# A decoder layer: how the reciprocals of the self-attention sums reach their place

## What was changed

The reciprocals of a batch go to one tile `a_r` of 128 x 32, of which 16 columns are used and the rest is set to zero once, by GpSimd. VectorE transposes it in 32x32 blocks (`sa_rT`). The DMA queue writes its 16 useful rows of each block to DRAM with four stores (`so_store`), waits for them, and reads them back with four loads (`so_load`), each of which gives 32 partitions the same 512 numbers. The steps `so_rd` of TensorE and ScalarE and the wide copies on VectorE are gone, and the bank that `so_rd` filled leaves the ring. The lists of all engines are in a new order; the diff of those is left out but for VectorE's first lines.

```diff
@@ -374,8 +370,8 @@
         a_m = {u: sb(f"a_m{u}", [P, 4, KC, P if u == "A" else T]) for u in MASKED_BY_VECTOR}
         a_p = sb("a_p", [P, KC, 4, 3, P])
         a_sum = sb("a_sum", [P, TT, KC, 4])
-        a_r = sb("a_r", [P, TT, KC, 4])
-        a_rb = sb("a_rb", [P, TT, KC, 4, L])
+        a_r = sb("a_r", [P, L])
+        a_rT = sb("a_rT", [P, L])
         a_rd = sb("a_rd", [P, KC, T])
         a_y = sb("a_y", [P, KC, T])
...
+        st_r = sem("st_r")
+        ld_rd = sem("ld_rd")
...
+        recips = [nc.dram_tensor(f"recips{i}", (TT * HS, P), F32).ap() for i in range(B)]
+
+            @element
+            def so_store(i):
+
+                sp.wait_ge(*sa.after("dve", "rT", i))
+                for a in range(Q4):
+                    sp.dma_start(recips[i][0:TT * HS, a * L:(a + 1) * L], a_rT[a * L:a * L + TT * HS, :]).then_inc(st_r, 16)
+
+            @element
+            def so_load(i):
+
+                sp.wait_ge(st_r, 16 * Q4 * (i + 1))
+                for c in range(KC):
+                    sp.wait_ge(*so.after("dve", f"y{c}", i - 1))
+                for r in range(Q4):
+                    sp.dma_start(a_rd[r * L:(r + 1) * L, :, :].rearrange("p c q -> p (c q)"),
+                                 recips[i][4 * r:4 * (r + 1), :].rearrange("(o j) q -> o (j q)", o=1).to_broadcast([L, KC * T])).then_inc(ld_rd, 16)
...
-        sa.invA.0 sa.wideA.0 sa.invB.0 sa.wideB.0 sa.mxA.1 sa.mxB.1 so.y1.0 pro.v6.0 sp.stat0.3 sp.stat1.3 sp.aggr0.3
-        sp.aggr1.3 so.y0.0 so.resid.0 pro.v3.0 xp.stat0.0 xp.stat1.0 xp.aggr0.0 xp.aggr1.0 pro.v4.0 sa.mkA.2
...
+        sp.stat0.3 sp.stat1.3 sp.aggr0.3 sp.aggr1.3 sa.invA.0 sa.mkA.1 sa.rT.0 sa.mxA.1 sa.mxB.1 pro.v6.0 so.y0.0
+        so.y1.0 sp.stat0.4 sp.stat1.4 sp.aggr0.4 sp.aggr1.4 so.resid.0 xp.stat0.0 xp.stat1.0 xp.aggr0.0 xp.aggr1.0
...
             f2_store(0, 0)
+            so_store(5)
+            so_load(5)
             f2_store(0, 1)
             f2_store(1, 1)
+            so_store(6)
+            so_load(6)
             f2_store(1, 0)
+            so_store(7)
+            so_load(7)
...
+            def pro_ar():
+                nc.gpsimd.memset(a_r[:, :], 0.0).then_inc(pro.sem["pool"], 1)
...
-            @element
-            def so_rd(i):
-                for c in range(KC):
-                    act.wait_ge(*so.after("dve", f"y{c}", i - 1))
-                copied(so, "so", "rd", i, flat(a_rd))
...
-                dve.wait_ge(*so.after("pe", "rd", i - 1))
-                nc.vector.reciprocal(a_r[:, qt, :, :], a_sum[:, qt, :, :]).then_inc(sa.sem["dve"], 1)
-                dve.wait_ge(*sa.after("dve", f"inv{u}", i))
-                nc.vector.tensor_copy(a_rb[:, qt, :, :, :], a_r[:, qt, :, :].unsqueeze(3).to_broadcast([P, KC, 4, L])).then_inc(sa.sem["dve"], 1)
+                dve.wait_ge(*sa.after("dve", "rT", i - 1))
+                if i == 0:
+                    dve.wait_ge(*pro.after("pool", "ar", 0))
+                nc.vector.reciprocal(a_r[:, 0:TT * HS].rearrange("p (r c t) -> p t c r", r=4, c=KC)[:, qt], a_sum[:, qt, :, :]).then_inc(sa.sem["dve"], 1)
+
+            @element
+            def sa_rT(i):
+
+                for u in ("A", "B"):
+                    dve.wait_ge(*sa.after("dve", f"inv{u}", i))
+                if i >= 1:
+                    dve.wait_ge(st_r, 16 * Q4 * i)
+                nc.vector.transpose(a_rT[:, :], a_r[:, :]).then_inc(sa.sem["dve"], 1)
...
             def so_y(i, c):
                 dve.wait_ge(*so.after("pe", f"pv{c}", i))
-                dve.wait_ge(*so.after("act", "rd", i))
+                dve.wait_ge(ld_rd, 16 * Q4 * (i + 1))
                 dve.wait_ge(*so.after("pe", "wo", i - 1))
                 nc.vector.tensor_tensor(a_y[:, c, :], bank("so", f"pv{c}", i)[:, 0:T], a_rd[:, c, :], op=ALU.mult).then_inc(so.sem["dve"], 1)
...
-            def so_rd(i):
-
-                free("so", "rd", i)
-                for u in ("A", "B"):
-                    pe.wait_ge(*sa.after("dve", f"wide{u}", i))
-                for c in range(KC):
-                    for qt in range(TT):
-                        last = nc.tensor.transpose(bank("so", "rd", i)[:, c * T + qt * P:c * T + (qt + 1) * P], a_rb[:, qt, c, :, :].rearrange("p r l -> p (r l)"), ident[:, :])
-                last.then_inc(so.sem["pe"], 1)
-
```

More of the change, by code:

```diff
@@ L521, in _ @@
             sp.dma_start(fb2_s[:, :, :], fb2.to_broadcast([P, TT * D]).rearrange("p (t d) -> p t d", t=TT)).then_inc(ld_fb, 16)
+            so_store(0)
+            so_load(0)
+            so_store(1)
+            so_load(1)
+            so_store(2)
+            so_load(2)
+            so_store(3)
+            so_load(3)
+            so_store(4)
+            so_load(4)
             f2_store(0, 0)
+            so_store(5)
+            so_load(5)
             f2_store(0, 1)
             f2_store(1, 1)
+            so_store(6)
+            so_load(6)
             f2_store(1, 0)
+            so_store(7)
+            so_load(7)
             f2_store(2, 0)
+            f2_store(2, 1)
             f2_store(3, 0)
-            f2_store(2, 1)
             f2_store(3, 1)
             f2_store(4, 0)
+            f2_store(4, 1)
             f2_store(5, 0)
-            f2_store(4, 1)
             f2_store(5, 1)
@@ L738, in _ @@
             xp_rstd(0)
+            sp_rstd(4)
             xp_norm(0)
-            sp_rstd(4)
             sp_norm(4)
+            sp_rstd(5)
+            xp_b2(0)
             xs_split(0, 0)
@@ L754, in _ @@
             xp_norm(2)
-            xp_b2(1)
-            f1_quant(0, 1)
-            f1_quant(0, 0)
-            f1_scale(0, 1)
-            xs_split(2, 0)
-            xp_b2(2)
+            f1_quant(0, 0)
+            pro_t1()
+            f1_quant(0, 1)
+            xs_split(2, 0)
+            sp_rstd(6)
+            xs_split(2, 1)
+            pro_t2()
+            f1_scale(0, 1)
+            xp_b2(1)
             f1_scale(0, 0)
-            xs_split(2, 1)
+            f1_b2(0)
             sp_norm(6)
-            pro_t2()
@@ L765, in _ @@
-            f1_b2(0)
             f1_quant(1, 0)
             f1_quant(1, 1)
-            f1_scale(1, 0)
             xp_rstd(3)
             xp_norm(3)
-            f1_scale(1, 1)
-            xp_b2(3)
-            f1_b2(1)
-            f2_rms(0, 1)
+            f1_scale(1, 0)
             f2_rms(0, 0)
             f2_quant(0, 0)
+            f2_rms(0, 1)
+            xp_b2(2)
+            f1_scale(1, 1)
+            f2_scale(0, 0)
+            f2_quant(0, 1)
             xp_rstd(4)
+            xp_norm(4)
@@ L778, in _ @@
+            f2_scale(0, 1)
             sp_rstd(7)
-            f2_quant(0, 1)
-            xp_norm(4)
+            sp_norm(7)
             xs_split(3, 0)
-            f2_scale(0, 0)
+            f1_b2(1)
             xs_split(3, 1)
-            sp_norm(7)
+            f1_quant(2, 0)
             xs_split(4, 0)
-            f2_scale(0, 1)
-            f1_quant(2, 0)
-            xp_b2(4)
+            xs_split(4, 1)
+            f2_rms(1, 1)
+            f1_quant(2, 1)
+            f1_scale(2, 1)
@@ L804, in _ @@
+            f1_quant(3, 0)
+            xs_split(5, 1)
             f2_rms(2, 1)
-            xs_split(5, 1)
             f2_quant(2, 1)
-            f1_scale(3, 1)
+            f1_scale(3, 0)
             f2_rms(2, 0)
+            xp_b2(4)
             f2_quant(2, 0)
+            xp_b2(5)
             xp_rstd(6)
+            f2_scale(2, 1)
             xp_norm(6)
-            f2_scale(2, 1)
-            f1_scale(3, 0)
-            f1_b2(2)
+            f2_scale(2, 0)
+            xp_b2(6)
             f1_quant(4, 1)
@@ L844, in _ @@
             f2_rms(4, 1)
+            f2_scale(3, 1)
             f2_quant(4, 1)
             f1_quant(6, 0)
+            f1_b2(6)
+            f1_scale(6, 0)
             f1_quant(6, 1)
@@ L1063, in _ @@
             pro_k(1)
+            sa_exp(0, "A", 3)
+            sa_exp(0, "A", 1)
             sa_exp(0, "A", 2)
-            sa_exp(0, "A", 1)
-            sa_exp(0, "A", 3)
             sp_k(1)
+            sa_exp(0, "B", 1)
             sa_exp(0, "B", 3)
+            sa_exp(0, "B", 2)
+            sp_q(1)
+            sa_exp(0, "B", 0)
             sp_v(1)
-            sa_exp(0, "B", 0)
-            sp_q(1)
-            sa_exp(0, "B", 1)
-            f2_pre(1)
-            sa_exp(0, "B", 2)
+            sa_copy(0, "A", 1)
@@ L1087, in _ @@
+            sa_exp(1, "B", 3)
+            sp_q(2)
             sa_exp(1, "B", 2)
-            sa_exp(1, "B", 3)
-            sa_exp(1, "B", 1)
-            sp_q(2)
-            sa_exp(1, "A", 0)
             sa_exp(1, "B", 0)
             sa_exp(1, "A", 2)
+            sa_exp(1, "A", 3)
+            sa_copy(1, "B", 1)
+            sa_copy(1, "A", 0)
             sa_copy(1, "B", 3)
-            sa_copy(1, "A", 0)
-            sa_copy(1, "B", 2)
+            f2_pre(1)
+            sa_copy(1, "B", 0)
@@ L1122, in _ @@
-            sa_copy(2, "B", 3)
+            xs_exp(0, 0, 0)
+            xs_exp(0, 0, 1)
             xs_exp(0, 0, 3)
```

(379 more changed lines are left out.)

748 lines of the change are left out of this document (350 added, 398 removed).

## The computation

```python
def _L0_attn_ref(x, wq, wk_down, wv_down, wk_up, wv_up, wo):
    q = (x @ wq).reshape(Bq, Tq, N_KV, N_REP, HEAD_DIM)
    k_lat = (x @ wk_down).reshape(Bq, Tq, N_KV, D_LAT)
    v_lat = (x @ wv_down).reshape(Bq, Tq, N_KV, D_LAT)
    ...
    scores = jnp.einsum('bqhrd,bkhd->bhrqk', q, k) * scale
    scores = jnp.where(causal, scores, jnp.finfo(scores.dtype).min)
    probs = jax.nn.softmax(scores, axis=-1)
    y = jnp.einsum('bhrqk,bkhd->bqhrd', probs, v)
    y = y.reshape(Bq, Tq, N_HEADS * HEAD_DIM)
    return y @ wo

x = x + _L0_attn_ref(_layernorm(x, axis=-1), ...)
x = x + _L0_xattn_ref(_layernorm(x, axis=-1), ctx_768, ...)
x = x + _L0_ffn_ref(_layernorm(x, axis=-1), ...)
```

## Where the time went without the edit

| | us |
|---|---|
| time, median of 3 (301.0 to 301.45) | 301.38 |
| span of the profiled execution | 299.8 |
| TensorE matmuls busy | 283.1 (94%) |
| ScalarE busy | 237.7 (79%) |
| VectorE busy | 224.0 (75%) |
| GpSimd busy | 173.0 (58%) |
| chain that ended last, TensorE's share | 71% |

### One profiled run, no edit

How to read it: one execution, slowest core, us unless ns; L and a number is a source line. 1 busy time by engine, 2 the same in 40 slices (tenths; PEclk the granted TensorE clock), 3 DMA queues, 4 the chain that set the end, 5 groups by cost and what they waited for, 6 DMA issues and landing times.

```text
span 299.8 us, 9750 instructions
## 1 busy us (share of the span) xinstructions
PE 283.1 (94%) x3458; PEld 228.7 (76%) x3470; DVE 224.0 (75%) x423; ACT 237.7 (79%) x641; POOL 173.0 (58%) x368
## 2 busy tenths in 40 slices
PE   7897999999999999999999999999999999999664
PEld 6465777787888887779798888788878877788443
DVE  1149758585765655999948888898687979999994
ACT  0669988977289578999998769997888798698682
POOL 8234058154746691387745584526538878767861
PEclk9999999999999999999999999999999999999999
DMA  7999100000000000000000000000000000010012
GB/s 212 343 366 357 57 1 3 2 0 2 3 3 3 2 2 2 1 2 2 1 21 20 3 2 20 2 4 2 17 3 3 8 12 2 2 38 20 20 52 70
DMA packets 12103, 12.67 MB, mean 42 GB/s; under 512 B 1685, under 2 KB 11289, under 8 KB 12057
## 3 DMA queue, kind: packets, MB, share of 16 engines
q1 hardware_dynamic: 10648, 11.40, 11.6%
q10 hardware_dynamic: 1408, 0.67, 0.8%
HBM read 9.96 MB, written 2.10 MB: 40 GB/s over the span
## 4 chain that ended last, share of the span: by engine, by line
PE 71%; POOL 9%; DVE 7%; issue 6%; DMA 3%; ACT 2%; SPq 1%; DVEq 0%; POOLq 0%; ACTq 0%
PE bank L1947 8%; PE bank L2141 8%; PE bank L2150 7%; PE bank L2029 7%; PE quad L2114 5%; PE bank L2132 5%; PE quad L2008 4%; PE bank L1953 4%; PE quad L2091 3%; PE bank L2041 3%; PE bank L2170 3%; DMA xres<-in_x 3%; PE bank L2189 2%; PE bank L1941 2%; PE bank L1980 2%
## 5 line engine op out<-in xcount | busy, mean ns | idle before, releaser
L964 ACT ACTIVATE c_p<-quad 77x512 f32<-77x512 f32 x64 | 33.8, 596 | 7.3 <-PE quad L2118 7.3
L927 ACT ACTIVATE a_p<-bank 128x512 f32<-128x512 f32 x48 | 27.2, 608 | 7.7 <-PE bank L2029 7.4
L918 ACT ACTIVATE a_sB<-quad,a_nmB 128x256 f32<-128x256 f32 x64 | 29.8, 491 | 4.2 <-DVE a_nmB L1454 4.1
L2141 PE MATMUL bank<-c_y,xw_s 128*128 128x128 f32 x256 | 32.0, 278 | 0.4 <-DVE c_y L1520 0.4
L2141 PEld LDWEIGHTS bank<-c_y,xw_s 128*128 128x128 f32 x256 | 30.1, 192 | 1.4 <-issue 1.0
L2150 PE MATMUL bank<-xw_s,c_h 128*128 128x256 f32 x128 | 30.8, 383 | 0.0
L1501 DVE TENSOR_REDUCE c_nm<-quad 128x16 f32<-128x1232 f32 x16 | 23.0, 1436 | 7.6 <-PE quad L2091 7.3
L2150 PEld LDWEIGHTS bank<-xw_s,c_h 128*128 128x128 f32 x128 | 23.2, 190 | 3.1 <-ACT c_h L973 0.2
L1604 DVE SCALAR_TENSOR_TENSOR f_h<-bank,f_s,fb_s 128x512 f32<-128x512 f32 x28 | 20.4, 743 | 6.9 <-PE bank L2170 4.1
L918 ACT ACTIVATE a_sA<-a_mA,a_nmA 128x128 f32<-128x128 f32 x64 | 25.2, 411 | 0.0
L973 ACT ACTIVATE c_h<-bank,xb_s 128x128 f32<-128x128 f32 x64 | 18.3, 374 | 7.1 <-PE bank L2141 7.1
(11 more groups left out here) (167 smaller groups left out, 778.1 us busy)
## 6 DMA issues: line engine op xcount, KB each, us to landing
out<-f_o SPq DMA_DIRECT2D x16, 128.0 KB, 1.7
xres<-in_x SPq DMA_DIRECT2D x1, 1536.0 KB, 10.0
c_p<-in_wqT SPq DMA_DIRECT2D x2, 512.0 KB, 7.0
c_p<-in_wo SPq DMA_DIRECT2D x1, 1024.0 KB, 9.7
f_h<-in_fw1T SPq DMA_DIRECT2D x1, 1024.0 KB, 12.2
fw_t<-in_fw2T SPq DMA_DIRECT2D x1, 1024.0 KB, 11.2
xw_s<-in_xw SPq DMA_DIRECT2D x2, 512.0 KB, 9.4
fb_s<-in_fb SPq DMA_DIRECT2D x1, 512.0 KB, 6.4
```

The costliest lines, as they stand in the source:

```text
L918: nc.scalar.activation(s[:, r, c, :], scores, ACT.Exp, bias=nm[:, r, c:c + 1], accum_out=a_sum[:, qt, c, r:r + 1]).then_inc(sa.sem["act"], 1)
L927: nc.scalar.activation(dst, src, ACT.Copy).then_inc(sa.sem["act"], 1)
L964: nc.scalar.activation(c_p[0:M, :, qt * P:(qt + 1) * P].rearrange("p (c j g) t -> p c j g t", c=KC, g=Q2)[:, :, j, :, :], quad[0:M, j, :]. ...
L2141: last = mm(bank("xm", f"w1{t}", i)[:, m * P:(m + 1) * P], xw1_s[:, c, m * P:(m + 1) * P], c_y[:, t, c, :], start=c == 0, stop=c == KC - 1)
```

## Measured

Change in run time: +2.8%.

| | before | after |
|---|---|---|
| time, median | 301.19 us | 309.69 us (4 runs, 307.94 to 311.42) |
| ratio to before, 95% interval | | 1.0281 (1.0247 to 1.0314) |
| span of the profiled execution | 299.8 us | 306.1 us |
| TensorE matmuls busy | 283.1 us | 283.8 us |
| mean granted clock of TensorE | 1.000 | 0.983 |

The kernel became 8.5 us slower. The profiled execution of after is the lowest of its four (307.94 us).

The account below looks back on a forecast made before the run. TensorE was taken to set the pace, busy 40.00 of 40.00 us from 60 us: 301.4 - 3.5 (transposes) + 1.7 (batch 0) + 0.5 (other batches) = 300.1, a little more gained, so 299.6 us; 8 in 10 between 296.4 and 303.2.

Parts of the forecast that it names:

- The length of the trip: Reciprocals through DRAM, per batch: four store issues, a landing, four load issues and a further 2 us, about 7 us.
- the cover: In VectorE's new order, 5.7 to 9 us of work between transpose and first multiplication nearly covers the trip, batches 1 to 7.
- the 0.5 us for all batches but the first: Batches 1 to 7: the loss left over where VectorE's work nearly covers the trip, 0.5 us together.
- the 1.7 us: Batch 0: the trip ends at 41 us, the projection starts at about 41.9 instead of 40.2, stalling TensorE about 1.7 us.
- The saving: TensorE, which has no idle time: 32 removed transposes, one per 0.11 us, give back about 3.5 us.
- a small gain: Relieved ScalarE and VectorE and the new order together give a little more, taking the sum from 300.1 to 299.6 us.
- The named rival: Trip of 9 us or more, VectorE stands 1 to 3 us in most batches: about 304 us; slower in all 0.29.

## Afterwards

### Why the prediction was wrong

The forecast was 299.6 us with a range of 296.4 to 303.2; measured were 309.69 us against 301.19.

**The main cause.** VectorE, which works in order, waits for a trip through DRAM of 6.9 to 8.1 us, and TensorE, which had almost no idle time, stands behind it. When the multiplications took a tile of ones and waited for nothing, with all stores and loads still made, the kernel took 301.84 us instead of 309.69, 7.85 us less. Part of that is the granted clock: in runs with the same mean clock of 0.983 the waits cost 4.6 us. In the queue order of before the same pair measured 299.03 and 307.87 us: 8.84 us, and 7.2 to 8.6 us at equal clock.

**The length of the trip was about right.** It was estimated at about 7 us from the issue time of 0.38 us and a landing of 1.7 us; 6.9, 7.4 and 8.1 us were measured in the first three batches.

**What failed first is the cover, and with it the 0.5 us for all batches but the first.** The prediction said that 5.7 to 9 us of VectorE's work stand between the transpose and the first multiplication in batches 1 to 7. In batch 2 only one copy of 0.42 us stood there (the new list of VectorE has `sa.rT.2 pro.v0.0 so.y0.2`), and VectorE stood 7.49 us. It would have stood 5.0 us there without any trip, for TensorE's product; the room was thus 5.6 us for a trip of 8.1. In profiles of the new order with and without the waits, the residual addition of batch 2 comes 1.8 us later for it, and batches 6 and 7 add another 1.8, in sum about 3.5 us where 0.5 was put. With the multiplication of batch 2 moved behind five other steps, the kernel took 305.83 us instead of 309.69; the profiles put 1.1 us of this to the moved step, and much of the rest goes with a higher clock.

**What failed second is the price of a stall at batch 0.** As idle time the 1.7 us was well sized: TensorE stood 1.9 to 2.2 us there in three kernels with the waits. But half clock followed. In the order of before, where the pair of kernels can be compared batch by batch, the projection behind the stall started 2.4 us later and then took 1.5 us longer, since the granted clock was 0.50 behind it. The end comes later by 3.9 us at batch 0, 0.9 at batch 1, 2.5 at batch 4 and 1.6 at batch 7, the four batches with under 5 us of room for a trip of 6.4 to 7.2, and by nothing at the others. A TensorE that is never idle has no slack in which a stall could be made good. In the profile of the changed kernel itself TensorE stood only 0.34 us at batch 0, because half clock in the startup had made it late already: there the forecast stall was absent by luck.

**The saving was oversized.** TensorE's 32 transposes were to give back 3.5 us. In the order of before, without waits, 2.3 us came (301.32 to 299.03). Why it is less is not shown.

**The new order was taken for a small gain and is a loss.** Without waits it takes 301.84 us where the order of before takes 299.03. Its startup lets TensorE idle for 2.17 us at 12.9 us and 1.85 us at 30.6 us. In the profile of after, the granted clock is about 0.5 in the 2 us windows behind both; the mean is 0.983, against 1.000 before. The Trainium skill, page "TensorE: Matmul & The Clock Gate", section "HAM oscillation — how this bites in real kernels", tells of kernels in which waits let the clock fall, so that part of the work behind runs at half speed. The trace agrees: clock 1.00 before the thin stretches, 0.52 and 0.50 behind them. In runs with the same mean clock of 0.994 the two orders are about 1.8 us apart (a median of 301.25 us in five runs against one run of 299.50); the other 1.0 of the 2.8 us goes with the clock. With the startup's order of before put back alone the kernel took 307.98 us, in a spread of 304.88 to 310.21 that leaves the startup's share open.

**The sum.** Work removed -2.3, order +2.8 and waits +7.85 us make +8.4, against +8.5 measured. The three are the differences along a chain of kernels from before to after, so that they add up by construction and confirm nothing. The split into order and waits is also one of medians with different clocks: why the changed kernel had 0.983 or 0.978 in all four runs, and the one without waits had 0.994 in five of ten, stays open. In the profile of the changed kernel two of the three stretches at half clock lie ahead of the first trip; in other kernels a stretch lies right behind a stall for the trip.

The named rival was a trip of 9 us or more, with VectorE standing 1 to 3 us in most batches, TensorE out of banks, and about 304 us. It was the right kind of mechanism: VectorE stood for the trip in five of eight batches of the changed kernel, and in batch 2 TensorE waited 1.72 us for a group of banks that VectorE had yet to read. A trip of 7 to 8 us was enough.

### What to carry to other kernels

Price a new latency batch by batch against the room that the in-order queue leaves between producer and consumer, and read that room for every batch; where TensorE is saturated, take each shortfall as lost nearly whole, and reckon with half clock behind a stall of some 2 us: it stood behind the three such stalls at batch 0 here, and not behind one of 2.28 us at batch 4. A step that is off the critical engine in busy time (here 4.7 us of VectorE's copies and 4.8 us of ScalarE's) is no saving if its replacement has to be waited for. The quickest test of such a change is to let the consumer read a constant tile and keep everything else: it gave the most that the change could gain in the old order (299.03 us) and the price of the waits at once. Pairs of runs with the same mean clock keep the clock out of such a price: here it fell from 7.85 to 4.6 us.

### What the runs showed of the hardware

A store of 2 KB landed in a median of 1.4 us and a load that spreads 2 KB to each of 32 partitions in 2.0 us; the four issues of each kind, 0.42 us apiece, took as long again on the one queue.

The same program is granted different clocks. The kernel that awaits nothing, in the new order, took 301.03 to 301.37 us in the five runs with a mean clock of 0.994, and 302.32 to 304.25 us in those with 0.989 and 0.983. Windows view of its profile, behind the same gap of about 2.1 us at 13 us:

```profile
12.00:14.00 2.00, 0.98 (x11) 0.60 (x12) 0.97 (x4) 1.43 (x5) 0.40 (x2) 1.00 1.09 352
14.00:16.00 2.00, 2.00 (x12) 1.57 (x11) 0.00 (x0) 1.12 (x4) 1.90 (x3) 1.00 1.12 336
```

Here the clock stayed at 1.00 where the changed kernel's fell to 0.52. A gap of that size thus loses the clock in some executions and not in others. This goes with the wider spread of the changed kernel (307.94 to 311.42 us, against 300.8 to 302.04 in 24 runs of the kernel before), but may not be all of it: its runs with a mean clock of 0.983 and 0.978 lie 3.1 us apart, and one more stretch of 3.8 us at half clock would cost 1.9 at most.
